# An attention and gated FFN kernel on eight cores: normed tokens transposed by TensorE, and the first loads of two stages issued one stage earlier

## The chip, the cores and the metric

One Trainium2 chip, all 8 NeuronCores. Each core computes one of the 8 sequences of the batch by itself; the cores share nothing but memory bandwidth. The metric is the device time in microseconds of the slowest core. A core has TensorE (PE, matmuls into PSUM, with its weight loads listed as PEld), VectorE (DVE), ScalarE (ACT), GpSimd (POOL) and the DMA queues of SyncE (SP) and POOL, which feed 16 DMA engines. The two queues' transfers run on the same 16 engines.

## The reference, cut to what matters

```python
# per core: x [2048 tokens, 2048], one of 8 sequences
xn = layernorm(x)
q, k, v = xn @ Wq, xn @ Wk, xn @ Wv     # 16 heads of 2*128; 4 groups of keys (2*128) and values (128)
q, k = rope(q), rope(k)
a1, a2 = softmax(causal(q1 @ k1.T)), softmax(causal(q2 @ k2.T))   # two maps a head
att = softmax(causal(a1 - lam * a2)) @ v
s = (rmsnorm(att) * w * (1 - lam_init)) @ Wo
h = square(relu(int8_quant(hadamard(xn)) @ ternary(W_up).T))
g = silu(int8_quant(hadamard(h)) @ ternary(W_down).T)
out = x + s * g
```

## The kernel before, in words

The program is a chain of blocks. A block ends when all its engines have ended, so each stage starts from a barrier.

**Front** (`_front`, L218 to L457). It goes over the tokens in 16 tiles of 128 rows, and over chunks `c` of 4 tiles (512 tokens). A tile `t` is loaded by POOL's queue (L242, into one of three `xt`, once the tile three before it is normed), its moments are taken on DVE (L405, L410), the deviation on ACT (L346), the normed tile `xnb` is written in bf16 on ACT (L353). SP's queue then transposes it by DMA (`turn_tiles`, L259) into `xn` [128, 16, 2048], in which features lie on partitions. From `xn`, PE takes the Hadamard transform of a chunk in 8 steps `k` (`hadamard`, L291: 16 matmuls of 128x512 in each, an upper half in `psB` and a lower half in `psL`); ACT copies the upper half out (L360), DVE forms sum and difference (`pair`, L427 and L428). After step 7 DVE takes the largest magnitude of the chunk (`largest`, L433, one instruction over 8192 columns); PE transposes it (L328), DVE makes the scale (L439 to L446), PE spreads it over the partitions (L335), DVE quantises (L453, four instructions) and ACT widens to bf16 (L373); SP stores the result (L277). PE also forms the values of each tile (`values`, L313: 16 matmuls), which ACT copies out (L366) and SP stores (L264).
The order on each engine is written out by hand. On PE, chunk 0's eight steps come first; then for each chunk `values` of two tiles, steps 0 and 1 of the next chunk, the transposition of the maximum, `values`, the scale's matmul, `values`, and steps 2 to 7 of the next chunk. On DVE, the moments of the next four tiles lie behind the pairs of steps 1, 3, 5 and 7. Two loads of weights lie in POOL's queue among the tiles: `wv` behind tile 3 (L245) and two `pw` (L249).

**Projections** (`_project`). 160 groups of 16 matmuls (L545) over `xn` give keys and queries, rotated on ACT and DVE and stored to memory by POOL's queue (L530). SP's queue streams the FFN weights through (`w32`, L512) to find their mean magnitude.

**Attention** (`_attention`). 256 steps `t` (head times query tile). PE: energies (L733, L737); ACT: first exponential (L769, up to 128x1024 in one instruction) and second (L780); DVE combines; SP's queue transposes the probabilities by DMA (L701, `PT<-P`) for PE's product with the values (L747). `P` has 4 buffers, so the second exponential of step t waits for the transposition of step t-4. SP starts the block with the loads of keys and values of groups 0 and 1 and of the queries of heads 0 and 1 (L674 to L682). POOL adds the causal mask to one block a step (L886), and moves FFN weights.

**Output projection** (`_wo`). 4 chunks of output columns by 16 token tiles, 16 matmuls each (L958). POOL's queue loads a chunk of `wo` in 4 pieces of 512 KB (L945), two chunks at the block's start. **FFN** (`_ffn`). Not touched.

## Time and profile before

| | us |
|---|---|
| median of 3 runs | 3235.55 (3234.87 to 3249.21) |
| the profiled execution, its own time | 3240.51 |
| its span on core 5, the slowest | 3239.0 (other cores from 3172.3) |
| front, to the first matmul of the projections, core 5 | 401.2 |
| projections, core 5, first to last matmul's start | 401.2 to 957.9 |
| attention, first energies to last values | 983.5 to 1921.5 |
| output projection | 1954.0 to 2176.1 |
| FFN | 2189.0 to the end |
| busy in the span: PE, DVE, ACT, POOL | 2614.9, 2061.1, 1609.2, 545.1 |

A row of a timeline gives start and duration in us, engine, line, operation, output<-input, shape and count, and in brackets the idle time of the engine just before it with what ended it. Waits give us in total, times, and the longest.

### The profile page before, as it was taken

What the parts mean: (1) busy time and instruction counts of PE and PEld (TensorE: products, weight loads), DVE (VectorE), ACT (ScalarE), POOL (GpSimd) and SP (SyncE); (2) the same over time, 40 slices, a digit from 0 to 9 for tenths busy, and PEclk for the clock granted to TensorE, in tenths of its full rate; (3) what the DMA queues carried; (4) which work ended last, traced back from release to release, by engine and by line L of the source; (5) the groups of instructions that cost most, each with busy time, mean ns of one, the idle gap of its engine ahead of it and who ended that gap; (6) DMA issues with size and microseconds to landing.
All of it is one profiled execution on the core that took longest, in us unless ns stands there. A gap on an engine that the chain in (4) does not pass through costs nothing. (4 is left out here: it accounts for less than half of the span.)

```text
span 3239.0 us, 43965 instructions; the slowest of 8 cores (3172.3 to 3239.0 us)
## 1 busy us (share of the span) xinstructions
PE 2614.9 (81%) x12736; PEld 1227.0 (38%) x12736; DVE 2061.1 (64%) x2945; ACT 1609.2 (50%) x3212; POOL 545.1 (17%) x673
## 2 busy tenths in 40 slices
PE   0456699999985666676666648989999999999998
PEld 0122244444432333343333323434444444444443
DVE  1455567776755888888888864542699826834920
ACT  1122244444437999999999961113334053153021
POOL 0000000000002333332333220000000410510333
PEclk9777899999996777777777769999999999999999
DMA  8976297777617778788786769963312522532444
GB/s 136 98 115 89 74 280 208 220 206 218 195 41 172 151 148 159 163 155 168 147 159 144 152 128 234 274 200 94 88 56 86 171 69 86 172 97 88 137 141 152
DMA packets 515676, 475.18 MB, mean 147 GB/s; under 512 B 376177, under 2 KB 417650, under 8 KB 498034
## 3 DMA queue, kind: packets, MB, share of 16 engines
q1 hardware_dynamic: 475042, 361.21, 46.3%
q0 software_dynamic: 40400, 111.16, 14.4%
q8 instruction: 108, 1.77, 0.2%
q14 instruction: 126, 1.03, 0.1%
HBM read 342.26 MB, written 73.40 MB: 128 GB/s over the span
## 5 line engine op out<-in xcount | busy, mean ns | idle before, releaser
L733 PE MATMUL psE<-kg,qh 128*128 128x512 bf16 (+3 forms) x1280 | 447.5, 453 | 306.1 <-ACT eb L769 277.3
L769 ACT ACTIVATE eb<-psE 128x1024 bf16<-128x1024 f32 (+7 forms) x768 | 606.0, 871 | 1.6 <-PE psE L737 1.0
L545 PE MATMUL psP<-xn,pw 128*128 128x512 bf16 x2560 | 556.1, 380 | 12.4 <-PEq L237 12.2
L1205 PE MATMUL psD<-dnw,K 128*128 128x512 fp8e4 x2048 | 453.7, 384 | 14.5 <-ACT gb L1266 8.7
L545 PEld LDWEIGHTS psP<-xn,pw 128*128 128x128 bf16 x2560 | 250.8, 98 | 316.7 <-issue 17.2
L1174 PE MATMUL psU<-fxq,upw 128*128 128x512 bf16 x1536 | 348.3, 380 | 12.5 <-DMA upw<-w_h 12.5
L780 ACT ACTIVATE P<-eb,R 128x128 bf16<-128x128 bf16 (+15 forms) x256 | 330.9, 1293 | 28.1 <-DMA PT<-P 23.0
L733 PEld LDWEIGHTS psE<-kg,qh 128*128 128x128 bf16 x1280 | 121.3, 113 | 519.6 <-issue 517.5
L1205 PEld LDWEIGHTS psD<-dnw,K 128*128 128x128 bf16 x2048 | 202.4, 99 | 266.3 <-issue 33.3
L1354 POOL TENSOR_TENSOR gb<-gb,fsx 128x512 f32<-128x512 f32 x64 | 93.4, 1460 | 964.7 <-ACT gb L1266 932.1
L1266 ACT ACTIVATE gb<-psD,beta 128x512 f32<-128x512 f32 x64 | 44.0, 687 | 414.2 <-PE psD L1205 345.2
L958 PE MATMUL psS<-wos,attT 128*128 128x512 bf16 x1024 | 222.5, 381 | 32.1 <-DMA wos<-wo 32.1
L747 PE MATMUL psA<-vg,PT 128*128 128x128 bf16 x2176 | 215.1, 259 | 26.3 <-DMA PT<-P 25.9
L1174 PEld LDWEIGHTS psU<-fxq,upw 128*128 128x128 fp8e4 x1536 | 150.4, 98 | 225.6 <-issue 66.8
L769 ACT ACTIVATION_READ_ACCUMULATOR eb<-psE 128x1 f32 x768 | 231.8, 307 | 0.0
L575 ACT COPY Xs<-psP 64x512 f32<-64x512 f32 x160 | 93.2, 582 | 278.0 <-DVE qkst L623 202.8
L1282 DVE TENSOR_TENSOR fW<-fW 128x1024 f32<-128x1024 f32 x28 | 34.3, 1225 | 296.7 <-ACT fW L1227 295.5
L826 DVE TENSOR_TENSOR eb<-eb 128x128 bf16<-128x128 bf16 (+15 forms) x256 | 192.0, 750 | 45.5 <-DVE eb L824 45.5
L1244 ACT ACTIVATE rb<-psU 128x512 f32<-128x512 f32 x128 | 76.5, 597 | 270.1 <-PE psU L1174 270.1
L886 POOL TENSOR_TENSOR eb<-eb,tri_s 128x128 bf16<-128x128 bf16 x256 | 158.4, 621 | 266.3 <-ACT eb L769 264.7
L747 PEld LDWEIGHTS psA<-vg,PT 128*128 128x128 bf16 x2176 | 178.2, 119 | 53.5 <-issue 46.7
L619 DVE TENSOR_TENSOR m1b<-psP,ctab 128x512 f32<-128x512 f32 x160 | 110.2, 689 | 132.0 <-ACT Xs L576 132.0
(154 smaller groups left out, 3699.3 us busy)
## 6 DMA issues: line engine op xcount, KB each, us to landing
w<-wffn SPq DMA_DIRECT2D x64, 1024.0 KB, 7.2
aw<-wffn POOLq DMA_DIRECT2D x64, 512.0 KB, 5.0
ow<-wffn SPq DMA_DIRECT2D x32, 1024.0 KB, 7.9
upw<-w_h SPq DMA_DIRECT2D x128, 256.0 KB, 2.6
dnw<-w_h SPq DMA_DIRECT2D x64, 512.0 KB, 4.2
pw<-wkq POOLq DMA_DIRECT2D x20, 1024.0 KB, 12.9
xt<-x POOLq DMA_DIRECT2D x16, 1024.0 KB, 21.9
qT_h<-qkst POOLq DMA_DIRECT2D x32, 512.0 KB, 3.8
```

Source lines behind the costliest of these rows:

```text
L545: op = e.matmul(psP[n % NP][:, :], wst[u % 3][:, ec, (i // 4) * 128:(i // 4 + 1) * 128], xn[:, ec, (i % 4) * 512:(i % 4 + 1) * 512], start ...
L619: e.tensor_mul(m1b[b][:, :], psP[n % NP][:, :], ctab[c][:, sl]).then_inc(m1d, 1)
L733: op = e.matmul(psE[u % 3][:, b4 * 128:(b4 + k) * 128], qp[:, c * T + qt * 128:c * T + (qt + 1) * 128], kp[:, col:col + k * 128], start=Tr ...
L747: op = e.matmul(psA[m % 2][:, q, :], PT[t % NP][:, kt, :], vg[gr % 2][:, kt * 128:(kt + 1) * 128], start=(kt == 0), stop=(kt == qt))
L769: e.activation(eb[c][t % (4 - c)][:, b * 128:(b + nb) * 128], psE[u % 3][:, 0:nb * 128], AF.Exp, scale=ISQ, accum_out=Za[:, a:a + 1]).then ...
L780: e.activation(P[r][:, 0:ks], eb[0][t % 4][:, 0:ks], AF.Exp, scale=R[:, 2 * r:2 * r + 1], accum_out=Z2[:, t % 16:t % 16 + 1]).then_inc(ysd, 1)
L826: e.tensor_add(e0[:, 0:ks], e0[:, 0:ks], e1[:, 0:ks]).then_inc(dif, 1)
L886: e.tensor_tensor(d, d, tri_s[:, :], AO.add).then_inc(dg, 1)
L958: op = e.matmul(psS[n % 4][:, :], attT[:, k * T + t * 128:k * T + (t + 1) * 128], wos[ch % 2][:, k, :], start=(k == 0), stop=(k == 15))
L1174: op = e.matmul(psU[n % 2][:, :], upw[n % 3][:, f, :], xqs[c][:, f, :], start=(f == 0), stop=(f == 15))
L1205: op = e.matmul(psD[i][:, :], K2[:, 8 * k8 + k, i * 128:(i + 1) * 128], dnw[n % 3][:, k, :], start=(k8 == 0 and k == 0), stop=(k8 == 3 and ...
L1354: e.tensor_tensor(gb[m % 2][:, :], gb[m % 2][:, :], sx[:, i, :], AO.mult).then_inc(pm, 1)
```

## The change

Four things change.

1. **Front.** The DMA transposes are gone. PE transposes each normed tile in two halves of 8 blocks of 128x128 (`turn`) into two PSUM tiles `psT` (bf16), and ACT copies each half of 128x1024 into `xn` (`evacuate`). To have the PSUM for it, `psV` goes from two buffers to one, and the transposed maximum and the spread scale share one (`psS`). The order of PE and ACT is written anew: the turns of the next chunk's tiles lie after steps 5 and 7, and after each of the first two `values`; ACT widens between the copies of the values, no longer behind all four. The load of `wv` moves from behind tile 3 to behind tile 5.
2. **Allocation.** `attT` and `xn` are one tensor; `kg0`, `vg0` and both `qh` exist from the projections on; the second keys and values lie in `pw`.
3. **Projections.** At the end of SP's queue, behind the 64 loads of `w32`, stand the loads of the first keys, values and two heads' queries, which attention's SP no longer issues. They wait for the first 20 stores of L530.
4. **Attention and output projection.** At step 206 POOL issues the loads of chunk 0 of `wo` into `kg0`, `vg0` and the spare half of `pw1`. The block of the output projection loads chunks 1 and 2 at its start, and chunk 3 later.

```diff
+        kvl, ql = ([sem(f"a_{n}{i}") for i in range(2)] for n in ("kvl", "ql"))
+        wol = [sem(f"o_wl{i}") for i in range(2)]
+        with ExitStack() as pk:
+            alloc = lambda st_, n, sh, ty: st_.enter_context(nc.sbuf_tensor(n, sh, ty))
+            attT = alloc(pk, "attT", [128, H * T], BF16)
+            xn = attT[:, :].rearrange("p (f t) -> p f t", f=16)
+            pw = [alloc(pk, f"pw{i}", [128, 16, 256], BF16) for i in range(2)]
             xload = [sem(f"n_ld{i}") for i in range(3)]
             wload = [sem(f"p_wl{i}") for i in range(3)]
             with ExitStack() as px:
-                xt = [px.enter_context(nc.sbuf_tensor(f"xt{i}", [128, 2048], F32))
-                      for i in range(3)]
+                xt = [alloc(px, f"xt{i}", [128, 2048], F32) for i in range(3)]
                 _lambda(nc, sem, dve, locals())
                 _front(nc, sem, dve, locals())
+            kg0 = alloc(pk, "kg0", [128, 2 * T], BF16)
+            vg0 = alloc(pk, "vg0", [128, T], BF16)
+            qh01 = [alloc(pk, f"qh{i}", [128, 2 * T], BF16) for i in range(2)]
             _project(nc, sem, dve, locals())
-        with ExitStack() as pa:
-            attT = pa.enter_context(nc.sbuf_tensor("attT", [128, H * T], BF16))
+            kg1 = pw[0][:, :, :].rearrange("p a b -> p (a b)")
+            vg1 = pw[1][:, 0:8, :].rearrange("p a b -> p (a b)")
+            wox = pw[1][:, 8:16, :].rearrange("p a b -> p (a b)")
             _attention(nc, sem, dve, attT, locals())
...
-        psL, psB, psV = ([pt(f"ps{n}{i}", [128, 512]) for i in range(2)] for n in "LBV")
-        psX, psR = pt("psNX", [128, 512]), pt("psNR", [128, 512])
+        psL, psB = ([pt(f"ps{n}{i}", [128, 512]) for i in range(2)] for n in "LB")
+        psT = [pt(f"psT{i}", [128, 8, 128], BF16) for i in range(2)]
+        psV, psS = pt("psV", [128, 512]), pt("psNS", [128, 512])
...
-                    if t == 3:
+                    if t == 5:
...
-                def turn_tiles(c):
-                    for t in range(4 * c, 4 * c + 4):
-                        e.wait_ge(xnd, t + 1)
-                        e.dma_start(out=xn[:, :, t * 128:(t + 1) * 128], in_=xnb[t % 3][:, :],
-                                    transpose=True).then_inc(tr[t % 3], 16)
-
                 def store_v(t):
                     e.wait_ge(ve, t + 1)
                     e.dma_start(out=v_h.rearrange("p (g k d) -> p g k d", g=KVH, k=16)[:, :, t, :],
                                 in_=vb[t % 4][:, :].rearrange("p (g d) -> p g d", g=KVH)
                                 ).then_inc(vst[t % 4], 16)
 
-                turn_tiles(0)
                 for c in range(4):
-                    if c < 3:
-                        turn_tiles(c + 1)
...
                     if k == 0:
-                        for t in range(4 * c, 4 * c + 4):
-                            e.wait_ge(tr[t % 3], 16 * (t // 3 + 1))
+                        e.wait_ge(xe, 8 * c + 8)
...
                 def values(t):
-                    e.wait_ge(tr[t % 3], 16 * (t // 3 + 1))
-                    if t >= 2:
-                        e.wait_ge(ve, t - 1)
+                    e.wait_ge(xe, 2 * t + 2)
+                    if t:
+                        e.wait_ge(ve, t)
                     for ec in range(16):
-                        op = e.matmul(psV[t % 2][:, :], xn[:, ec, t * 128:(t + 1) * 128],
+                        op = e.matmul(psV[:, :], xn[:, ec, t * 128:(t + 1) * 128],
                                       wvs[:, ec, :], start=(ec == 0), stop=(ec == 15))
                     op.then_inc(mv_, 1)
 
-                for k in range(8):
-                    hadamard(0, k)
-                e.wait_ge(wvl, 16)
+                def turn(t):
+                    e.wait_ge(xnd, t + 1)
+                    for i in range(2):
+                        n = 2 * t + i
+                        if n >= 2:
+                            e.wait_ge(xe, n - 1)
+                        for j in range(8):
+                            op = e.transpose(psT[i][:, j, :],
+                                             xnb[t % 3][:, (8 * i + j) * 128:(8 * i + j + 1) * 128],
+                                             g["idn_s"][:, :])
+                        op.then_inc(tp, 1)
+
+                for t in range(4):
+                    turn(t)
+                hadamard(0, 0)
+                hadamard(0, 1)
                 for c in range(4):
+                    for k in range(2, 8):
+                        hadamard(c, k)
+                        if c < 3 and k in (5, 7):
+                            turn(4 * c + 4 + (k - 5) // 2)
+                    if c == 0:
+                        e.wait_ge(wvl, 16)
                     values(4 * c)
+                    if c < 3:
+                        turn(4 * c + 6)
                     values(4 * c + 1)
                     if c < 3:
+                        turn(4 * c + 7)
                         hadamard(c + 1, 0)
-                        hadamard(c + 1, 1)
                     e.wait_ge(mxd, c + 1)
+                    if c:
+                        e.wait_ge(qd, 4 * c)
                     for i in range(4):
-                        op = e.transpose(psX[:, i * 128:(i + 1) * 128], mx[:, i * 128:(i + 1) * 128],
+                        op = e.transpose(psS[:, i * 128:(i + 1) * 128], mx[:, i * 128:(i + 1) * 128],
                                          g["idf_s"][:, :])
                     op.then_inc(mt, 1)
+                    if c < 3:
+                        hadamard(c + 1, 1)
+                    e.wait_ge(dgd, c + 1)
+                    e.matmul(psS[:, :], g["ones_s"][:, :], diag[:, :], start=True,
+                             stop=True).then_inc(rep, 1)
                     values(4 * c + 2)
-                    e.wait_ge(dgd, c + 1)
-                    if c:
-                        e.wait_ge(qd, 4 * c)
-                    e.matmul(psR[:, :], g["ones_s"][:, :], diag[:, :], start=True,
-                             stop=True).then_inc(rep, 1)
                     values(4 * c + 3)
-                    if c < 3:
-                        for k in range(2, 8):
-                            hadamard(c + 1, k)
...
-                        e.wait_ge(tr[t % 3], 16 * (t // 3))
+                        e.wait_ge(tp, 2 * (t - 2))
                     e.activation(xnb[t % 3][:, :], xt[t % 3][:, :], AF.Identity,
                                  bias=negmr[t % 2][:, :], scale=rstd[t % 2][:, :]).then_inc(xnd, 1)
+
+                def evacuate(t):
+                    for i in range(2):
+                        e.wait_ge(tp, 2 * t + i + 1)
+                        e.copy(out=xn[:, 8 * i:8 * i + 8, t * 128:(t + 1) * 128],
+                               in_=psT[i][:, :, :]).then_inc(xe, 1)
...
+                    if t:
+                        evacuate(t - 1)
+                evacuate(3)
+                upper(0)
+                upper(1)
                 for c in range(4):
-                    for k in range(0 if c == 0 else 2, 8):
+                    a = 4 * c + 4
+                    for k in range(2, 8):
                         upper(8 * c + k)
                         if c < 3:
-                            if k % 2 == 0 and k >= 2:
-                                deviation(4 * c + 3 + k // 2)
-                            if k % 2 and k >= 3:
-                                normalise(4 * c + 3 + k // 2)
+                            if k % 2 == 0:
+                                deviation(a + k // 2 - 1)
+                            else:
+                                normalise(a + k // 2 - 1)
+                            if k == 5:
+                                evacuate(a)
+                            if k == 7:
+                                evacuate(a + 1)
                     if c < 3:
-                        deviation(4 * c + 7)
-                        normalise(4 * c + 7)
+                        deviation(a + 3)
+                        normalise(a + 3)
                     value(4 * c)
+                    if c < 3:
+                        evacuate(a + 2)
                     value(4 * c + 1)
                     if c < 3:
+                        evacuate(a + 3)
                         upper(8 * c + 8)
                         upper(8 * c + 9)
+                    for q in range(2):
+                        widen(4 * c + q)
                     value(4 * c + 2)
+                    widen(4 * c + 2)
                     value(4 * c + 3)
-                    for q in range(4):
-                        widen(4 * c + q)
+                    widen(4 * c + 3)
...
+                for i in range(3):
+                    e.wait_ge(qst[i], 16 * len(range(i, 20, 3)))
+                kvl, ql = g["kvl"], g["ql"]
+                e.dma_start(out=g["kg0"][:, :], in_=kT_h[:, 0:2 * T]).then_inc(kvl[0], 16)
+                e.dma_start(out=g["vg0"][:, :], in_=g["v_h"][:, 0:T]).then_inc(kvl[0], 16)
+                for h in range(2):
+                    e.dma_start(out=g["qh01"][h][:, :],
+                                in_=qT_h[:, 2 * h * T:(2 * h + 2) * T]).then_inc(ql[h], 16)
...
-                keys_values(0)
-                queries(0)
-                queries(1)
                 keys_values(1)
...
+                    if s == 206:
+                        e.wait_ge(av, 192)
+                        for k, to in enumerate((kg[0][:, 0:T], kg[0][:, T:2 * T], vg[0][:, :],
+                                                g["wox"][:, :])):
+                            e.dma_start(out=to.rearrange("p (k c) -> p k c", k=4),
+                                        in_=g["wo"][4 * k * 128:(4 * k + 4) * 128, 0:512]
+                                        .rearrange("(k p) c -> p k c", p=128)
+                                        ).then_inc(g["wol"][0], 16)
...
+        first = [g["kg0"][:, 0:T], g["kg0"][:, T:2 * T], g["vg0"][:, :], g["wox"][:, :]]
+
+        def weights(ch, k):
+            if ch:
+                return wos[ch % 2][:, k, :]
+            return first[k // 4][:, (k % 4) * 512:(k % 4 + 1) * 512]
+
         with nc.Block() as blk:
             @blk.gpsimd
             def _(e):
-                for ch in range(4):
-                    if ch >= 2:
+                for ch in range(1, 4):
+                    if ch >= 3:
```

## Rows read from the trace of the kernel before

**Rows 1.** Spans and granted clock of the cores.

```profile
core 7: 3230.7 us, clock 0.893
```

**Rows 2.** Projections' matmuls, core 5, then core 7: count, ns min/median/max, first and last start.

```profile
L545 PE MATMUL psP<-xn,pw x2560: 376/379/631, 401.2 to 957.9; 128*128 128x512 bf16 x197
...
L545 PE MATMUL psP<-xn,pw x2560: 377/379/634, 386.8 to 943.5; 128*128 128x512 bf16 x197
```

**Rows 3.** Windows of the front: length, busy by engine, PE's granted clock, DMA share, GB/s.

```profile
30.00:87.00 57.00, 0.30 (x1) 0.13 (x2) 4.57 (x14) 7.44 (x7) 3.03 (x5) 1.00 1.10 147
121.00:170.00 49.00, 5.53 (x18) 1.95 (x17) 13.99 (x2) 3.05 (x4) 0.53 (x1) 0.56 1.22 98
```

**Rows 4.** Waits in the front.

```profile
PE psB L291 <- DMA xn<-xnb: 151.5, 4, 64.7
```

**Rows 5.** Timeline of the front's start.

```profile
31.18 0.53 POOL L242 DMA_DIRECT2D xt<-x  x1 [27.79 <-ACT xnb L353]
...
46.75 2.47 DVE L405 BATCH_NORM_STATS2 bst<-xt 128x6 f32<-128x512 f32 x4 [15.20 <-DMA xt<-x]
...
50.09 2.09 ACT L353 ACTIVATE xnb<-xt,negmr,rstd 128x2048 bf16<-128x2048 f32 x1 [16.16 <-DVE negmr L418]
...
86.70 3.31 PE L291 MATMUL psB<-xn,h128b_s 128*128 128x512 bf16 x8 [64.74 <-DMA xn<-xnb]
```

**Rows 6.** Timeline of DVE in the front: largest, quantise, pair, moments.

```profile
121.05 13.95 DVE L433 TENSOR_REDUCE nmx<-nW 128x512 f32<-128x8192 f32 x1
...
304.95 2.47 DVE L405 BATCH_NORM_STATS2 bst<-xt 128x6 f32<-128x512 f32 x4 [2.25 <-DMA xt<-x]
...
308.79 14.01 DVE L433 TENSOR_REDUCE nmx<-nW 128x512 f32<-128x8192 f32 x1
326.27 0.69 DVE L439 TENSOR_REDUCE m1c<-psNX 128x4 f32<-128x512 f32 x1 [3.47 <-PE psNX L328]
...
330.65 8.88 DVE L453 TENSOR_TENSOR nqi<-nW,psNR 128x2048 int8<-128x2048 f32 x4 [2.08 <-PE psNR L335]
...
344.88 0.69 DVE L427 TENSOR_TENSOR nW<-psL,hs 128x512 f32<-128x512 f32 x1 [2.63 <-PE psL L291]
...
364.01 13.95 DVE L433 TENSOR_REDUCE nmx<-nW 128x512 f32<-128x8192 f32 x1
379.30 0.69 DVE L439 TENSOR_REDUCE m1c<-psNX 128x4 f32<-128x512 f32 x1 [1.34 <-PE psNX L328]
...
385.70 8.88 DVE L453 TENSOR_TENSOR nqi<-nW,psNR 128x2048 int8<-128x2048 f32 x4 [4.09 <-PE psNR L335]
```

**Rows 7.** Timeline of ACT, end of the front.

```profile
389.60 7.29 ACT L373 CAST nqbf<-nqi 128x2048 bf16<-128x2048 int8 x4
```

**Rows 8.** Timeline at the start of attention.

```profile
970.44 0.33 SPq L674 DMA_DIRECT2D kg<-kT_h  x1
...
983.52 0.27 PE L733 MATMUL psE<-kg,qh 128*128 128x128 bf16 x1 [25.25 <-DMA qh<-qT_h]
```

**Rows 9.** Timeline at the start of the output projection.

```profile
1930.53 1.29 SPq L976 DMA_DIRECT2D ow<-wffn  x3
...
1954.03 21.32 PE L958 MATMUL psS<-wos,attT 128*128 128x512 bf16 x92 [32.11 <-DMA wos<-wo]
```

**Rows 10.** Timelines of PE and ACT: nearest to the new instructions.

```profile
269.34 3.62 PE L313 MATMUL psV<-pwv,xn 128*128 128x512 bf16 x16
...
1904.33 3.39 PE L747 MATMUL psA<-vg,PT 128*128 128x128 bf16 x55
...
997.55 1.07 ACT L769 ACTIVATE eb<-psE 128x1024 bf16<-128x1024 f32 x1
```

**Rows 11.** Landing of the first three loads of x; then DMA issues of the page.

```profile
DMA to landing us min/median/max: 8.3/11.2/13.5
...
xt<-x POOLq DMA_DIRECT2D x16, 1024.0 KB, 21.9
...
wos<-wo POOLq DMA_DIRECT2D x16, 512.0 KB, 20.2
```

**Rows 12.** Waits in attention.

```profile
ACT P L780 <- DMA PT<-P: 23.0, 23, 4.3
```

More of the change, by code:

```diff
@@ L365, in value @@
                         e.wait_ge(vst[t % 4], 16 * (t // 4))
-                    e.copy(out=vb[t % 4][:, :], in_=psV[t % 2][:, :]).then_inc(ve, 1)
+                    e.copy(out=vb[t % 4][:, :], in_=psV[:, :]).then_inc(ve, 1)
                 def widen(m):
@@ L924, in _wo @@
     mm, ev = sem("o_mm"), sem("o_ev")
-    wl = [sem(f"o_wl{i}") for i in range(2)]
+    wl = g["wol"]
     sto = [sem(f"o_st{i}") for i in range(4)]
```

19 lines of the change are left out of this document (7 added, 12 removed).

## The prediction, made before the changed kernel ran

> **What bounds the kernel now.** I read the spans of the cores first, then the waits of the front, then its windows and timelines, last the two other stage starts. From the projections' first matmul to the end all cores take nearly the same: core 5 2837.8 us (3239.0 less 401.2), core 7 2843.9 us (3230.7 less 386.8) [rows 1, 2]. What differs is the time at which the projections begin. So the front's length sets the slowest core. In it PE waits 151.5 us, in four waits, for the transposed tokens [rows 4]. While it waits, the DMA engines are full (share 1.10 and 1.22) and move only 147 and 98 GB/s, and DVE is nearly idle or in one reduction [rows 3]. Where no transposition is late, the bound is a loop through three engines, taken apart below. Attention begins 13.1 us after its block (970.44 to 983.52), waiting for queries [rows 8]; the output projection 23.5 us after its block (1930.53 to 1954.03), waiting for weights [rows 9].
>
> **Front, until the first Hadamard step.** Tile 3 is the last needed. Its load is issued at 31.18 and its moments begin at 46.75 [rows 5], 15.5 us, with two transpositions and the 2 MB of `wv` issued beside it. The first three loads of x land after 8.3, 11.2 and 13.5 us [rows 11]. With the transpositions and `wv` out of the way I take 10 us (bounds 8.3 and 15.5), so 41.2. From landing to the norm of tile 2 it is 3.3 us (46.75 to 50.09) [rows 5], so 44.5 to 46.6. Then ACT's new order counts: both halves of tile 1, norm of tile 3, tile 2, tile 3. No row has this copy. The nearest are a 1024-wide read of PSUM, 1.07 us, and the 2048-wide norm out of SBUF, 2.09 us (a half is 1.05) [rows 5, 10]; the bounds are 0.6 and 2.1, I take 1.0. That gives 48.6 for tile 1, 49.6 to 51.7 for the norm of tile 3 (1 us for its scale), 53.7 for tile 2 and, with tile 3's last half turned behind it, about 56. Before it was 86.70 [rows 5]. **Gain 30.7 us.**
>
> **PE's transpositions.** The nearest row is 55 matmuls of 128x128 in 3.39 us, 0.062 us each; the bound above is a 128x512 matmul, 0.216 us (16 in 3.62) [rows 10]. A tile has 16: 1.0 us, at most 3.5. I take 1.1. Per chunk four are added. One, behind step 5, is on the path; the others lie under the 14 us of `largest`, in which PE has two `values` (6.9 us), up to three turns (3.3) and one Hadamard step (3.5), 13.7 us in all. So this cover is just used up; at 3.5 us a turn it is gone and each chunk pays some 8 us. ACT's copies (8 us a chunk) fall into its idle time; ACT and PE both end the new step 0 just before `largest` does.
>
> **The chunks.** Let Q be the start of a chunk's first quantisation. First chunk: from the first step to `largest` it was 34.4 us (86.70 to 121.05) [rows 5, 6], plus 1.1 for the turn; `largest` 14.0; then 1.3 to the scale's reduction (364.01 + 13.95 to 379.30) and 4.4 to Q (326.27 to 330.65) [rows 6], 5.7 together. Q0 = 56.0 + 35.5 + 14.0 + 5.7 = 111.2. The period: from Q to the pair of step 2 it is 14.2 (330.65 to 344.88), to the end of step 7 19.0 (to 363.9), then a turn 1.1, the last moments and shift 3.8 (304.95 to 308.79, which no longer wait for x), `largest` 14.0, and 5.7 [rows 6]: 57.8. The last period has no turn and no moments: 52.9.
> The change adds two waits here. The second of the late `values` waits for the only `psV`: ACT copies it behind two widenings (2.2 us apart on DVE), so PE stands from about Q+3.2 to Q+7.1. Behind PE stand this `values` and steps 2 to 7. And the fourth widening needs the buffer of the first, whose store now stands in SP's queue behind the store of the fourth values: it ends near Q+17.1, not Q+11.2 (the four took 7.29 us from 389.60, Q3 385.70) [rows 6, 7], with the upper half of step 2 behind it on ACT. DVE then starts step 2 some 3.6 us late, but has 1 to 2 us of slack a step pair to catch up. PE's clock may also fall in the stand: one more cold stretch. I charge 2 us a period (bounds 0 and 7). Q1 = 171.0, Q2 = 230.8, Q3 = 285.7. The tail from Q3 to the projections was 15.5 us (401.2 less 385.70) and grows by 5.9 for the late widening: 21.4. The projections begin at 307.1, not 401.2. **Gain 94.1 us**, the 30.7 within it.
>
> **Projections and attention's start.** Four loads stand at the end of SP's queue, behind the last `w32`, so nothing waits behind them; the 20 stores that they need are long done. Attention's PE starts with the block: 13.1 us less 0.3. **Gain 12.8 us**; bounds 0 (if the loads are not there yet) and 13.1. The allocation and `kg1` in `pw0` cost nothing: that buffer is first wanted a quarter into attention.
>
> **Step 206.** Values of group 2 are done then, so POOL hardly waits; four issues put the mask of one tile about 2 us late. The four loads (a load of `wo` lands after 20.2 us, two chunks at once) [rows 11] run beside the DMA transpositions of the probabilities. ACT loses 23.0 us to those in all of attention, at most 4.3 at once [rows 12]. **Loss 3 us**, bounds 0 and 20 (the full landing).
>
> **Output projection.** PE starts with the block: 1954.03 less 1930.6. **Gain 23.4 us**, bounds 0 and 23.5. Late next is DVE's first ternary tile, for which SP holds the stores; four PSUM and four store buffers cover that, and chunks 1 and 2 have 55 us (16 tiles of 3.45) to land.
>
> **Sum.** Core 5: 94.1 + 12.8 - 3 + 23.4 = 127.3, span 3111.7. As all cores now have the same front, the core with the longest rest counts: core 7's is 6.1 longer [rows 1, 2]. 3117.8, and 1.5 around the span (3240.51 less 3239.0): **3119 us**, 121 below the profiled execution. That execution lies 5 above the median of the runs, which I put down to the front's varying length; it would go with it, so I take nothing off.
>
> **A rule that speaks against this.** In the front the engines are full at 98 GB/s while the transpositions run [rows 3]. The Trainium skill (Advanced Engine Details and Errata, X-Bar Transpose) states that on trn2 transposing DMAs are as fast as plain ones, at 350 to 400 GB/s. By that rule the queue's time belongs to the other loads, and taking out the transpositions frees little: rival 1. The rows at 98 GB/s don't agree with it.
>
> **Rivals.** (1) x stays late. All loads of x land after a median of 21.9 us [rows 11]. If this is their own time, tile 3 costs 5.5 us more, and the last tile of a chunk, loaded once the norm of step 3 ends (Q+20.7), comes at Q+42.6 where it is wanted at Q+34.3: 8.3 us in three chunks. 3119 + 5.5 + 25 = 3150. For it: the load beside `wv`. Against: the first three at 8.3 to 13.5. (2) The moved loads are given back: attention loses 20 us behind step 206 and its start gains nothing, as the queries' loads collide with the last `pw`: 3119 + 17 + 13 = 3149. For it: 20.2 us landings; against: the 4.3. (3) The other side: the transpositions don't hold PE at its full clock. PE was half idle before; the first matmuls after a wait start 0.42 us apart, not 0.216 [rows 5, 10]. At the low level a chunk needs 192 matmuls of 0.427 (82 us), 64 transpositions of 0.12 (8) and 2 for the scale, with waits 95 us: Q0 about 141 (`values`, turns and a step outlast `largest` by 10), projections at 141 + 3 x 95 + 21 = 447, 46 later than before. Less 33 for the other gains: 3254. It decides from projections later than 434. Against: the steps of chunk 3, mostly warm soon after a 5.6 us stand.
> The Trainium skill (TensorE: Matmul & The Clock Gate, PE-mode transpose) says that transposes don't count as busy for the clock gate, and gives about 275 ns for one. By it 16 take 4.4 us, and the clock could fall as in rival 3; no row here shows a bf16 transpose.
>
> **Chances.** Forecast 0.79, x late 0.08, loads given back 0.07, slower 0.06. The likeliest one's own range is 3098 (no stalls charged, core 5's rest) to 3140. The range 3095 to 3156 takes in rivals 1 and 2. About 0.5% (16 us) is what a measurement can tell: faster 0.93, within 0.02, slower 0.05.
>
> **What would show it.** First Hadamard step at 56, first quantisations at 111, 171, 231 and 286, projections at 307 on every core alike; a turn of 1.1 us; x landed before its moments; PE's granted clock in the chunks above 0.85; attention's first matmul under 1 us after its block; no wait above 6 us near step 206; no wait for `wo`. It is wrong if the projections begin after 340, if the cores still spread by over 20 us, or if either stage start keeps a wait above 5 us.

## Result and the profile after

The changed kernel's profiled execution took 3132.32 us, beside 3240.51 for the kernel before. Over the runs the ratio of the two is 0.9684, with a 95% interval of 0.9635 to 0.9733: 102 us of 3237, with bounds of 86 and 118. The forecast was 3119, in a range of 3095 to 3156. (The median of its four runs, 3180.68, can't be read as it stands: in some runs of most kernels one die has a lower granted clock, here in those of 3219 and 3288 us, so the times and ratios in this document go by the other runs, here 3132 and 3142.)

The spans of the cores, as in [rows 1]:

```profile
core: us from the first to the last instruction, mean granted TensorE clock
core 0: 3113.8 us, clock 0.904
...
core 2: 3105.1 us, clock 0.906
...
core 5: 3130.8 us, clock 0.911
```

They spread over 25.7 us now. To see where the time went, I cut each core's span at the first matmul of each stage. The table has means over the eight cores in us, each worked out from the first and last start of that stage's matmul line. "Attention" runs from its first matmul to the output projection's first matmul, so the wait at that border is in it. "Head 12" is the interval between the query loads that SP issues in heads 12 and 13 (on core 5 at 1588.70 and 1654.34), in which the loads of step 206 are issued.

| | before | after |
|---|---|---|
| front, until the projections' first matmul | 375.6 (334.4 to 401.2) | 303.5 (301.5 to 304.9) |
| projections | 555.6 | 559.7 |
| gap before attention | 25.2 | 12.9 |
| attention | 968.3 | 952.4 |
| head 12 within it | 58.5 | 65.6 |
| output projection | 222.6 | 224.3 |
| gap before the FFN | 14.4 | 14.6 |
| FFN to the end | 1051.2 | 1053.1 |
| span | 3212.9 | 3120.4 |

The mean core gained 92.5 us: 72.1 in the front, 12.3 and 15.9 at the two borders, less some 8 in three places. The slowest core gained 108.2, as it was the one with the longest front.

**Front.** The timeline of DVE and PE, core 5, at the places of [rows 5, 6] (start, length, engine, line, instruction, and in brackets the idle time before it and what ended it):

```profile
36.22 2.47 DVE L444 BATCH_NORM_STATS2 bst<-xt 128x6 f32<-128x512 f32 x4 [4.78 <-DMA xt<-x]
...
50.71 3.57 PE L290 MATMUL psB<-attT,h128b_s 128*128 128x512 bf16 x8 [1.25 <-ACT attT L377]
...
106.81 8.88 DVE L492 TENSOR_TENSOR nqi<-nW,psNS 128x2048 int8<-128x2048 f32 x4 [2.08 <-PE psNS L355]
...
133.45 1.06 PE L322 MATMUL psT<-idn_s,xnb 128*128 128x128 bf16 x16
...
166.04 8.88 DVE L492 TENSOR_TENSOR nqi<-nW,psNS 128x2048 int8<-128x2048 f32 x4 [2.08 <-PE psNS L355]
225.05 8.88 DVE L492 TENSOR_TENSOR nqi<-nW,psNS 128x2048 int8<-128x2048 f32 x4 [2.08 <-PE psNS L355]
281.18 8.88 DVE L492 TENSOR_TENSOR nqi<-nW,psNS 128x2048 int8<-128x2048 f32 x4 [2.37 <-PE psNS L355]
```

The last tile of x that the first step needs has landed at 36.22, the first Hadamard step starts at 50.71, and the quantisations start at 106.8, 166.0, 225.1 and 281.2: periods of 59.2, 59.0 and 56.1 us. A turn of one token tile is sixteen matmuls in 1.06 us. The windows of those chunks (length, busy us and instructions of each engine, PE's granted clock, DMA share, GB/s), against [rows 3]:

```profile
45.00:107.00 62.00, 53.53 (x281) 26.11 (x282) 37.85 (x53) 28.66 (x33) 3.40 (x6) 0.97 0.65 152
107.00:166.00 59.00, 48.66 (x263) 23.40 (x262) 46.38 (x56) 30.32 (x32) 2.86 (x5) 0.97 0.49 134
...
225.00:281.00 56.00, 40.55 (x167) 17.29 (x166) 34.87 (x28) 13.05 (x14) 0.00 (x0) 0.85 0.16 47
```

The DMA engines, full before, are now half idle. The wait of [rows 4] is gone; the loads of x land in 5.6 us (median) instead of 21.9 [rows 11]. What is left are small waits between three engines (waited for, us in total, times, longest):

```profile
PE psV L311 <- ACT vb L390: 24.3, 8, 3.9
DVE nW L466 <- ACT hs L384: 20.5, 5, 9.0
ACT nqbf L397 <- DMA xq_h<-nqbf: 16.4, 4, 4.3
```

The first is the stand of the late values, the second the pair of steps 2 and 3 that comes late behind it, the third the fourth widening behind the first one's store: the waits that the prediction named.

**Start of the projections.** PE's and DVE's timeline, core 3:

```profile
304.86 26.87 PE L592 MATMUL psP<-attT,pw 128*128 128x512 bf16 x112 [10.84 <-PEq L245]
334.94 10.35 PE L592 MATMUL psP<-attT,pw 128*128 128x512 bf16 x34 [3.21 <-DVE m1b L666]
...
331.91 2.29 DVE L634 TENSOR_REDUCE acc<-w 128x1 f32<-128x2048 f32 x1 [39.78 <-DMA w<-wffn]
```

A stall that was not there before: DVE stands 39.8 us for the first 1 MB of `w`, all seven PSUM buffers of PE fill, PE waits 3.2 us and starts again at a lower clock (granted 0.66 from 333 to 343). The other cores wait 2.0 to 3.4 us at this place, core 2 not at all. Before, core 3's PE ran through, though DVE waited 30.2 us for the same load.

**Attention.** Its first matmul comes 0.3 us behind the loads' issues at 875.58, where it took 13.1 in [rows 8]:

```profile
875.88 0.26 PE L775 MATMUL psE<-kg,qh 128*128 128x128 bf16 x1 [12.46 <-PEq L542]
...
1622.94 1.51 POOL L956 DMA_DIRECT2D kg<-wo  x2
1626.17 0.74 POOL L956 DMA_DIRECT2D vg<-wo  x1 [1.72 <-issue]
1626.90 0.76 POOL L956 DMA_DIRECT2D pw<-wo  x1
...
1645.30 0.40 ACT L822 ACTIVATE P<-eb,R 128x128 bf16<-128x128 bf16 x1 [5.27 <-DMA PT<-P]
```

Step 206 issues its four loads from 1622.94 on, and ACT then meets waits for the transposed probabilities. Over attention, against [rows 12]:

```profile
PE psA L789 <- DMA PT<-P: 36.9, 23, 5.3
ACT P L822 <- DMA PT<-P: 34.2, 30, 5.3
```

**Output projection.** No wait for its weights, against [rows 9]; DVE's first ternary tile is late by 10.7 us, as forecast, and nothing waits for it. But ACT now waits for the stores of its staging buffers, and PE twice for ACT; neither wait was there before:

```profile
1834.17 3.57 PE L1015 MATMUL psS<-kg,attT 128*128 128x512 bf16 x8 [8.81 <-PEq L712]
...
1841.66 1.29 DVE L1061 TENSOR_SCALAR owneg<-ow,thr 128x2048 fp8e4<-128x2048 f32 x1 [10.73 <-DMA ow<-wffn]
```

```profile
ACT sstg L1026 <- DMA s_h<-sstg: 77.1, 19, 7.3
PE psS L1015 <- ACT sstg L1026: 2.6, 2, 1.9
```

### The profile page after: what moved, and what is told of

Read it like the earlier page. It is cut to its first block and busy times, and to the rows that moved or that the text cites. A ratio compares the mean times of both kernels' runs of the same rounds, so it can differ in the third digit from the quotient of the medians.

```text
span 3130.8 us, 44547 instructions; the slowest of 8 cores (3105.1 to 3130.8 us)
## 1 busy us (share of the span) xinstructions
PE 2621.2 (84%) x12992; PEld 1236.8 (40%) x12992; DVE 2059.2 (66%) x2945; ACT 1638.3 (52%) x3244; POOL 541.4 (17%) x673
## 5 line engine op out<-in xcount | busy, mean ns | idle before, releaser
L592 PE MATMUL psP<-attT,pw 128*128 128x512 bf16 x2560 | 555.4, 380 | 13.6 <-PEq L245 10.9
L1262 PE MATMUL psD<-dnw,K 128*128 128x512 fp8e4 x2048 | 453.6, 384 | 14.4 <-ACT gb L1323 8.7
L592 PEld LDWEIGHTS psP<-attT,pw 128*128 128x128 bf16 x2560 | 250.7, 98 | 317.3 <-issue 17.5
L822 ACT ACTIVATE P<-eb,R 128x128 bf16<-128x128 bf16 (+15 forms) x256 | 332.7, 1300 | 38.3 <-DMA PT<-P 34.2
L775 PE MATMUL psE<-kg,qh 128*128 128x512 bf16 (+3 forms) x640 | 221.6, 447 | 154.7 <-ACT eb L811 140.7
L775 PE MATMUL psE<-pw,qh 128*128 128x512 bf16 (+3 forms) x640 | 216.7, 437 | 151.5 <-ACT eb L811 150.3
L1339 DVE TENSOR_TENSOR fW<-fW 128x1024 f32<-128x1024 f32 x28 | 34.3, 1225 | 303.8 <-ACT fW L1284 302.6
L1015 PE MATMUL psS<-wos,attT 128*128 128x512 bf16 x768 | 166.2, 379 | 2.6 <-ACT sstg L1026 2.6
L775 PEld LDWEIGHTS psE<-kg,qh 128*128 128x128 bf16 x640 | 59.0, 112 | 262.7 <-issue 260.9
L775 PEld LDWEIGHTS psE<-pw,qh 128*128 128x128 bf16 x640 | 58.9, 111 | 252.8 <-issue 251.2
## 6 DMA issues: line engine op xcount, KB each, us to landing
pw<-wkq POOLq DMA_DIRECT2D x20, 1024.0 KB, 14.4
```

Source lines behind the costliest of these rows:

```text
L592: op = e.matmul(psP[n % NP][:, :], wst[u % 3][:, ec, (i // 4) * 128:(i // 4 + 1) * 128], xn[:, ec, (i % 4) * 512:(i % 4 + 1) * 512], start ...
L775: op = e.matmul(psE[u % 3][:, b4 * 128:(b4 + k) * 128], qp[:, c * T + qt * 128:c * T + (qt + 1) * 128], kp[:, col:col + k * 128], start=Tr ...
L822: e.activation(P[r][:, 0:ks], eb[0][t % 4][:, 0:ks], AF.Exp, scale=R[:, 2 * r:2 * r + 1], accum_out=Z2[:, t % 16:t % 16 + 1]).then_inc(ysd, 1)
L1015: op = e.matmul(psS[n % 4][:, :], attT[:, k * T + t * 128:k * T + (t + 1) * 128], weights(ch, k), start=(k == 0), stop=(k == 15))
L1262: op = e.matmul(psD[i][:, :], K2[:, 8 * k8 + k, i * 128:(i + 1) * 128], dnw[n % 3][:, k, :], start=(k8 == 0 and k == 0), stop=(k8 == 3 and ...
```

## Experiments

Nine kernels were run. Their stage means, in us, worked out as those of the table above, which has before and after:

| | front | projections | gap | attention | head 12 | output proj. | gap | mean span |
|---|---|---|---|---|---|---|---|---|
| e1_front_alone | 302.6 | 559.3 | 27.4 | 968.0 | 58.0 | 223.3 | 14.4 | 3147.2 |
| e2_loads_alone | 372.2 | 555.6 | 12.9 | 950.9 | 64.9 | 222.8 | 14.0 | 3180.8 |
| e3_no_wo_ahead | 302.8 | 558.5 | 12.9 | 968.9 | 57.6 | 223.0 | 13.8 | 3133.2 |
| e6_bare_transposes | 349.8 | 556.0 | 25.2 | 966.5 | 57.9 | 222.8 | 14.5 | 3186.8 |
| e4_store_order | 298.7 | 559.9 | 12.8 | 952.1 | 65.7 | 224.9 | 14.0 | 3113.5 |
| e5_turn_twice | 307.9 | 558.4 | 12.9 | 951.5 | 65.5 | 224.1 | 14.3 | 3120.4 |
| e8_spread | 303.2 | 560.0 | 12.9 | 946.9 | 58.9 | 225.4 | 13.8 | 3114.9 |
| e7_orders_spread | 284.0 | 558.8 | 12.8 | 946.7 | 57.9 | 224.8 | 14.3 | 3094.6 |
| e9_later | 285.1 | 562.7 | 12.8 | 948.8 | 58.0 | 222.8 | 17.3 | 3103.3 |

### The front alone, and the loads alone

The first keeps only the new front; the loads of keys, values, queries and output weights stand where they stood:

```
-                e.dma_start(out=g["kg0"][:, :], in_=kT_h[:, 0:2 * T]).then_inc(kvl[0], 16)
-                e.dma_start(out=g["vg0"][:, :], in_=g["v_h"][:, 0:T]).then_inc(kvl[0], 16)
-                for h in range(2):
-                    e.dma_start(out=g["qh01"][h][:, :],
...
+                keys_values(0)
+                queries(0)
+                queries(1)
                 keys_values(1)
```

> The new front alone; keys, values, queries and the first output weights are loaded at the start of their own blocks, as before. Theory (the change came out 13 us above the forecast because the loads at step 206 cost attention some 7 us and because the cores, now in step, get their transfers later): the projections begin near 304 us on all cores; attention waits 12.8 us and the output projection 23 us more than in the changed kernel, head 12 to 13 is 7 us shorter, and the late landings stay (the FFN's first matmul over 13 us behind its predecessor's last, median landing of the FFN weights in attention near 6.0 us): 3132 + 12.8 + 23.4 - 7 = 3161 us. Rival (all of the 13 us comes from the loads that were moved and the tiles shared for them): those landings are as before (12.9 us and 5.0 us) and the time is 3151 us.

Measured: 3158.77 to 3162.75 us, ratio 0.976 (0.9741 to 0.9779). The time is the theory's, but the late landings did not stay: the FFN weights in attention land after 5.0 to 5.3 us (median; cores 1, 3, 5 and 7), as in the kernel before, which was the rival's sign.

The second has the front of before, and all the moved loads:

> The old front with its DMA transposes, and the three sets of loads issued ahead as in the changed kernel. Theory: the cores stay spread over some 60 us, so their transfers land as before; gain 12.8 + 23.4 less 7 at step 206: 3237 - 29 = 3208 us, FFN's start gap near 12.9 us. Rival (moved loads cost all of the 13 us, 17 with the 3 forecast at step 206): 3237 - 36 + 17 = 3218 us, and the FFN's start gap near 18 us here too.

Measured: 3212.65 to 3217.33 us, ratio 0.9929 (0.9911 to 0.9946).

The parts add up within what can be told: 2.4% and 0.71% make 3.1%, and the whole is 3.16%. The front is three quarters of the change. In the table each part shows mainly in its own stages. The front alone is within 2 us of its expectation. The loads alone are about 7 us above theirs, nearer to the rival's 3218; but from the projections' start to the end the mean core is 28.7 us shorter, just the theory's 29. The rest lies in which core ends last: with the old front the cores still differ by some 55 us there, and core 7, now the slowest, has a rest 10 us over the others' middle. Head 12 costs 6.4 us more with the old front too. The gap before the FFN, a sign in both expectations, decides nothing: it is 14.4 us on the mean core before, 14.6 in the changed kernel, and 14.4 and 14.0 here.

### The loads of the output weights

Everything as in the changed kernel, but the first output weights are loaded where they were, at the start of the output projection:

```
-                    if s == 206:
-                        e.wait_ge(av, 192)
...
```

> The changed kernel, but the first output weights are loaded at the start of the output projection. Theory: that block waits some 23 us again and head 12 to 13 takes 58 us instead of 65: 3132 + 23.4 - 7 = 3149 us. If the loads at step 206 cost nothing, 3155 us.

Measured: 3143.61 to 3145.13 us, ratio 0.9712 (0.9689 to 0.9736). Head 12 takes 57.6 us again, so its 7 to 8 us (7.1 against the kernel before, 8.0 against this one) are the price of step 206. Attention with the border is 16.5 us longer than in the changed kernel: the border's wait is back, less that price. In the totals the two kernels can hardly be told apart (0.9712 and 0.9684, whose intervals overlap); by stages this part of the change is worth 12.8 us of mean span.

### The transpositions by themselves

The kernel before with the DMA transpositions, but without what ran beside them: `wv` is loaded in a piece, the first projection weights in small pieces, the rest is filled with a constant. So it leaves out most of the values and of two weight tiles.

```
-                        e.dma_start(out=wvs[:, :, :].rearrange("p k c -> p (k c)"),
-                                    in_=wv[:, :], max_dma_last_dim=4096).then_inc(wvl, 16)
+                        e.dma_start(out=wvs[:, 0, :], in_=wv[:, 0:512]).then_inc(wvl, 16)
```

> The kernel before, with its DMA transposes, but the loads of the values' weights and of the two projection tiles cut to a small piece (the rest of these tiles is filled with a constant, so values and first keys are not the reference's). Theory (the transposes themselves fill the DMA engines): PE still waits over 100 us for the transposed tokens. Rival, the rule that transposing transfers are as fast as plain ones: without the other weights the wait falls from 151 us to under 40, as 2 MB a chunk at plain speed take some 8 us.

Measured: 3216.19 us, one run. On its slowest core, core 1, the wait of the front, the DMA issues (KB each, median us from issue to landing), and a window:

```profile
PE psB L294 <- DMA xn<-xnb: 126.3, 4, 48.2
```

```profile
xt<-x POOLq DMA_DIRECT2D x16, 1024.0 KB, 15.5
xn<-xnb SPq DMA_TRANSPOSE x16, 15.7
```

```profile
87.00:121.00 34.00, 20.66 (x96) 9.19 (x94) 28.85 (x32) 11.44 (x13) 2.66 (x5) 0.88 1.10 140
```

In the kernel before, the same core waited 150.7 us; a transposition landed there after 16.2 us, a load of x after 28.0. What was taken away is nearly all of 4 MB of weights; the 16 MB of x and the stores are still there. It took 24 of 150 us, and left the transpositions at 15.7. That x is not what holds them shows by queue, from 125 to 136 us on the same core: packets, MB moved, and the time that the packets took as a share of the 16 engines.

```profile
q1 hardware_dynamic: 1095, 0.28, 122.7%
q0 software_dynamic: 88, 0.47, 14.2%
```

SP's queue, which has only transpositions then, takes all of the engines' time and moves 0.28 MB in 11 us, an estimated 25 GB/s; POOL's queue with the load of x moves more in a ninth of the time. So the transpositions are slow by themselves, not in the queue of others. Loads of x beside them still land after 15.5 us, with the transpositions gone after 5.6. So the late x of rival 1 was not x's own time but the transpositions'.

### Each turn made twice

```
+                        for j in range(8):
+                            op = e.transpose(psT[i][:, j, :],
+                                             xnb[t % 3][:, (8 * i + j) * 128:(8 * i + j + 1) * 128],
+                                             g["idn_s"][:, :])
                         op.then_inc(tp, 1)
```

> The changed kernel with each turn by the tensor engine made twice (256 more transposes of 128x128; the result is the same). It measures what the turns cost where they stand. Theory (the turns lie beside the vector engine's work): two more turns a token make about 2 us more of tensor engine, all but the first token's and those behind which a Hadamard step waits is covered; the projections begin 2 to 8 us later than 301 to 305 us. Rival (each turn is on the path): 32 turns of about 1.1 us each, the projections 25 to 40 us later. The granted clock in the front tells besides whether more of such work changes it: the theory has it unchanged.

Measured: 3130.01 to 3144.53 us, ratio 0.9674 (0.9645 to 0.9703), in totals no change from 0.9684. The projections begin 4.4 us later on the mean core, within the theory, but unevenly: from 303.5 to 315.6, where the changed kernel had 301.5 to 304.9. Eight of the added turns lie ahead of the first quantisation, which is not later (106.6 on the mean core, 107.0 in the changed kernel). Four lie in each of the first two periods, 4.2 us of PE each time. Where PE's granted clock in the first period is 0.97 in both kernels (cores 2, 3 and 4), it grows by 0.3 to 0.7 us; on the four cores where it is now 0.94, by 1.8 to 2.4. The last period has no turn in it and grows most, by 2.8 us on the mean core. There too the clock differs: core 3's PE stands 3.88 us in both kernels, and behind it sixteen matmuls of the values take longer (changed kernel, then this one; granted 0.86 and 0.76 over the period's first 12 us):

```profile
235.16 5.17 PE L311 MATMUL psV<-pwv,attT 128*128 128x512 bf16 x16 [3.88 <-ACT vb L390]
```

```profile
231.79 6.46 PE L311 MATMUL psV<-pwv,attT 128*128 128x512 bf16 x16 [3.88 <-ACT vb L394]
```

So the turns leave room under their cover, and most of what this run lost goes with a lower clock, which the theory had unchanged. That the clock is the cause, and why it is lower, is not shown.

### The order of stores and widenings

Two kernels. One moves only the stores of the third and fourth values in SP's queue:

```
-                    for t in range(4 * c, 4 * c + 4):
-                        store_v(t)
+                    store_v(4 * c)
+                    store_v(4 * c + 1)
                     for q in range(4):
+                        if q >= 2:
+                            store_v(4 * c + q)
                         m = 4 * c + q
```

> The changed kernel with one edit: SyncE stores the third and fourth values of a chunk after the second token's product in the projections' front instead of ahead of all four, so that the first round trips of the widened products no longer queue behind the last values' store. Theory (the queue's order): in the changed kernel the chunks follow each other by 59.2, 59.0 and 56.1 us, of which the vector engine's own work is about 55, and SyncE stands for 30.25 us behind the last values' store; with the stores interleaved the periods come down to about 56 and the projections begin 5 to 12 us earlier on every core, so the time is 5 to 12 us below the changed kernel's. Rival (the vector engine and the scalar engine's own order bind): the stand only changes its name, the projections still begin at 301 to 305 us and the time is the changed kernel's within 2 us.

Measured: 3125.43 to 3129.39 us, ratio 0.9645 (0.9613 to 0.9678). The projections begin at 298.7, 4.8 us earlier; just below the range expected, and not told apart from the changed kernel by the totals. And the gain is not where the theory had it: the three periods fall by 1.6 us in all (58.2 to 60.1 for the first two, not 56), the time from the last quantisation to the projections by 2.9, from 21.6 to 18.7. The wait for `xq_h` is gone from core 5's list, but the stand of PE is not:

```profile
ACT vb L392 <- PE psV L313: 32.4, 9, 5.0
PE psV L313 <- ACT vb L392: 24.2, 8, 3.9
```

The other also lets ACT round the third values ahead of the second widening, so that `psV` comes free earlier, and spreads the loads of step 206:

```
-                    for q in range(2):
-                        widen(4 * c + q)
-                    value(4 * c + 2)
+                    widen(4 * c)
+                    value(4 * c + 2)
+                    widen(4 * c + 1)
                     widen(4 * c + 2)
...
+                        if q == 1:
+                            store_v(4 * c + 2)
+                        if q == 3:
+                            store_v(4 * c + 3)
                         m = 4 * c + q
...
-                    if s == 206:
+                    if s in (202, 218, 234, 250):
```

> The changed kernel with three edits: the scalar engine rounds the third token's values before it widens the second product (and so for the last), SyncE's stores follow that order, and the output weights' loads are spread as in the run e8_spread. Theory (orders bind the chunk's period, the loads' clump binds attention): the projections begin 8 to 15 us before 301 to 305 us, attention's head 12 takes 58 to 60 us, and the time is 10 to 20 us below the changed kernel's. Rival (the vector engine binds the front and the loads cost their share anywhere): within 3 us of the changed kernel.

Measured: ratio 0.9574 (0.9541 to 0.9607), the profiled execution 3100.94 us. That is outside the changed kernel's interval, and the shortest of all kernels here. On core 5, the quantisations in DVE's timeline, then a wait:

```profile
105.45 8.88 DVE L496 TENSOR_TENSOR nqi<-nW,psNS 128x2048 int8<-128x2048 f32 x4 [2.08 <-PE psNS L359]
160.69 8.88 DVE L496 TENSOR_TENSOR nqi<-nW,psNS 128x2048 int8<-128x2048 f32 x4 [2.07 <-PE psNS L359]
216.11 8.88 DVE L496 TENSOR_TENSOR nqi<-nW,psNS 128x2048 int8<-128x2048 f32 x4 [2.08 <-PE psNS L359]
267.39 8.88 DVE L496 TENSOR_TENSOR nqi<-nW,psNS 128x2048 int8<-128x2048 f32 x4 [2.37 <-PE psNS L359]
```

```profile
PE psV L315 <- ACT vb L394: 15.1, 8, 2.8
```

Periods of 55.2, 55.4 and 51.3 us, about 4 us under the changed kernel's each. The front is 19.5 us shorter on the mean core, more than the 8 to 15 expected: 12.7 in the three periods, 6.3 between the last quantisation and the projections (21.6 to 15.4), and 0.5 ahead of the first. The stores alone gave 4.8; the rest, 14.7, is for ACT's order together with the stores' that follow it. These two were not run apart.

### The four loads of step 206, one at a time

> The changed kernel with the four loads of the first output weights issued one at a time in attention, at steps 202, 218, 234 and 250, instead of four together at step 206. Theory (the four transfers of 512 KB together delay the transposes of P that the scalar engine and the tensor engine wait for): the interval between the query loads of head 12 and head 13 falls from 64 to 67 us to about 58 to 60, and the time is 3 to 7 us below the changed kernel's. Rival (each load costs the transposes its own share, wherever it stands): the interval falls, but the later heads take the same time more, and the time is the changed kernel's within 2 us.

The edit is the second part of the one above. Measured: ratio 0.9641 (0.9609 to 0.9673), the profiled execution 3127.36 us; the totals don't tell it from the changed kernel, the stages do. Head 12 is back at 58.9 us, and attention as a whole is 5.5 shorter, so most of the 7 us is really gone and not moved. Waits of core 5 in attention:

```profile
PE psA L789 <- DMA PT<-P: 29.5, 22, 4.7
ACT P L822 <- DMA PT<-P: 22.7, 21, 3.3
```

ACT's wait fell from 34.2 to 22.7 us, the value of [rows 12]. One core's waits vary, though: in e7_orders_spread, with the same spread loads, it is 29.3. From attention's first matmul to its last product with the values the mean core takes 935.6 us without the loads (e3_no_wo_ahead), 943.2 with four transfers of 512 KB in one place and 937.7 with the same four apart: 7 to 8 us against 2.

### Two later edits

The first stands in the projections, the second in POOL's loads of the output weights:

```
         def due(j):
-            return 9 * j // 4
+            return 9 * j // 4 + 3
...
                 for ch in range(1, 4):
-                    if ch >= 3:
+                    if ch >= 2:
```

> The kernel of the run e7_orders_spread with two more edits, each in a stage of its own: in the projections the sums of |w| stand three products later in the vector engine's and the scalar engine's order, and in the output projection the load of the third set of output weights waits for the first set's products instead of being issued together with the second's. Theory: at the projections' start the vector engine stands some 31 to 40 us for its first 1 MB of w, the PSUM buffers fill, and the tensor engine waits 2 to 3 us and starts again at the low clock; without it the projections take 555 to 556 us on every core instead of 557 to 561 (2 to 4 us). And eight loads of 512 KB issued at once slow the output projection's other transfers: with four, it takes 222 to 223 us on every core instead of 223 to 228, and ow lands in about 8 us instead of 10.5. Together the cores' mean span falls from 3094.6 by 3 to 6 us. Rival (both follow from the cores being in step, whoever issues what): the wait behind w goes but the projections stay at 557 to 561 us, the output projection stays at 223 to 228, and the spans stay within 2 us.

Measured: ratio 0.9695 (0.961 to 0.9781), the profiled execution 3129.87 us, above the 0.9574 of the kernel it was made from: a miss. On six cores the projections took 555.4 to 555.7 us, just as the theory had it, and PE's wait is gone. On cores 0 and 1 they took 584.2 and 584.4. No wait explains it. Core 0's windows of PE (length, busy, instructions, granted clock, DMA share, GB/s), then core 2's:

```profile
355.00:390.00 35.00, 34.73 (x132) 0.81 0.62 173
390.00:425.00 35.00, 34.73 (x132) 0.81 0.59 158
425.00:460.00 35.00, 34.82 (x137) 0.83 0.68 177
460.00:495.00 35.00, 34.79 (x160) 1.00 0.74 194
```

```profile
355.00:390.00 35.00, 35.00 (x164) 1.00 0.94 235
```

From about 300, 15 us into the stage, until about 457 core 0 has a granted clock of 0.81, steady even in windows of 2 us, between the two levels of 1.2 and 2.4 GHz; then 1.00. None of the cores of before, of after or of e7_orders_spread has such a stretch (0.97 to 0.99 over the stage's first 170 us). In two further runs of this kernel two cores have spans of 3088 to 3096 us and the six others 3112 to 3126, about the same step. So it comes often with it, but why is not shown. That the pause of 3 us for `w` had kept the clock up is a guess. Nor is the chip ruled out: e7_orders_spread ran on another one. The kernel before, run on this chip beside e9_later, took its usual 3235.57 to 3241.03 us.

The output projection did take 222.8 us on the mean core instead of 224.8, but the gap behind it grew from 14.3 to 17.3, and `ow` landed after 10.9 us on core 5 (10.5 in e7_orders_spread), not after 8. So the edit gave nothing on balance, and eight loads at once are not what makes `ow` late: e3_no_wo_ahead issues eight at once too, and has `ow` after 7.6 us.

## Why the prediction was right, and where not

Core 5's account against the prediction's: its span came out at 3130.8, not 3111.7, 19.1 us more. By terms: front 2.6 less; attention 8.2 more; and 13.5 more in places where the prediction had no term (projections 1.8, output projection 3.6, the gap behind it 5.2, FFN 2.8, the gap before attention 0.1).

- **What bounds it: right.** The front's length set the slowest core. It is now 301.5 to 304.9 on all cores (mean 303.5). e6_bare_transposes shows that the transpositions themselves were the cause.
- **Landing of x: too long.** 5.2 us (issue 31.05, landed 36.22), where 10 was taken with a lower bound of 8.3. The first three loads, from which the bound was read, all run while the kernel's constants come in. From landing to the first step it took 14.5 us, as worked out (14.8). First step at 50.7, not 56.
- **Turns and copies: right in size, the cover too tight.** 1.06 us against 1.1, and 1.01 for a copy of half a tile against 1.0. Of the four turns a chunk one was charged. The rest was said to use up its cover (13.7 of 14.0), but e5_turn_twice adds 4.2 us to a period for 0.3 to 0.7 at the same clock: there was room left.
- **Periods: right in sum.** 59.2, 59.0 and 56.1 against 59.8, 59.8 and 54.9; quantisations at 107, 166, 225 and 281 against 111, 171, 231 and 286; tail 23.3 against 21.4. The charge of 2 us for PE's stand and the late widening was low, as both orders changed take about 4 us off a period; and the loop without them was put 2.5 us too long, 57.8 where e7_orders_spread has 55.3. The two errors cancel, which is luck.
- **Start of attention: right.** 12.7 us on core 5 against 12.8.
- **Step 206: right mechanism, size off.** Charged at 3 us, bounds 0 and 20; it measured 7 to 8 on the mean core (head 12), is there in the four kernels that have it (64.9 to 65.7), and gone in the two without (57.6, 58.0). The prediction reasoned from the longest single wait [rows 12]; what came were many waits of up to 5.3 us, each small, in one head.
- **Output projection: right at its start.** The border's wait for the weights is gone; e3_no_wo_ahead has it back (16.5 us net of the price of step 206). That the store buffers cover the rest held less well: PE waits 2.6 us for ACT, and the stage is 3.6 us longer on core 5.
- **All cores the same from there on: missed.** The prediction carried core 7's rest over. Core 7's came out as its sum has it (2811.2 us, where 2843.9 less 33.2 is 2810.7), but core 5's is 2826.3, and core 5 is the slowest; the 6.1 us added for core 7 covered a third of core 5's 19.1 by luck. For one thing, the projections' start got a new stall (DVE behind `w`, 2 to 3 us, and as much again in clock), worth 4.1 us on the mean core. The projections take 558.4 to 560.0 in the seven kernels with the new front that keep the order of `w`, and 555.6 to 556.0 in the three with the old. With the sums of |w| three products later the stall is gone (e9_later: 555.5 on six cores). Why `w` is late is less sure. The likeliest reason is that all cores now load `w`, 1 MB each, at the same time: from SP's first issue to DVE's start on it it was 24.1 us on core 3, before 20.6. That is argued, not shown, as no kernel held the cores apart. The spans spread by 25.7 us, over the 20 that the prediction had called a sign of being wrong; but the fronts spread by 3.4, and the rest arises later: 5.7 in the projections, 9.6 in attention, 4.4 in the output projection, 4.8 in the gap behind it, 5.6 in the FFN. Attention had 8.8 before too.
- **The rivals.** x was not late (1). The moved loads were not given back (2), though a third of the feared 20 us came. PE's clock on core 5 was 0.97 in the chunks (3), on the others 0.91 to 1.00, and fell to 0.85 in the last, which has no turns to make. At the front's start, where PE stands between them, a turn takes 1.86 to 1.93 us.

The Trainium skill (Advanced Engine Details and Errata, X-Bar Transpose) has transposing DMAs as fast as plain ones. The trace does not agree: at a full DMA share 98 to 147 GB/s were moved in all, and in e6_bare_transposes the transposing queue took all of the engines' time for an estimated 25 GB/s. By its other rule (TensorE: Matmul & The Clock Gate, PE-mode transpose) a turn of sixteen would be an estimated 4.4 us, and the 14 us of `largest` would have been overrun by an estimated 10 us a chunk. The trace shows 1.06, and the granted clock stayed at 0.91 or above in the chunks with turns. Whether transposes alone would hold the clock up no run here shows, as other matmuls always stand beside them.

## What to carry to other kernels

If the DMA engines read as full and move little, look for transposing transfers. Here, moving them to a tensor engine that was waiting for them anyway cost 1.06 us a tile, most of it covered, and freed the queue for every other load. A load moved ahead into a stage that waits on short transfers is best issued in pieces, some steps apart, since four at once cost 7 to 8 us here and apart 2. When a wait is taken out of a chain of engines, go through the fixed orders behind it again: here that gave 19.5 us in the front, a fifth of what the change itself brought.

## What the hardware showed that I had not expected

A granted clock of 0.81 held for nearly 160 us on a tensor engine that was busy without a break, on two cores of eight, which cost each 29 us; the same matmuls on the six others had 1.00. And in the kernels whose cores begin the projections within 2 to 12 us of each other, these take 3 to 4 us longer than in those whose cores begin 55 to 67 us apart, with the same order of instructions on each core. That the starting together is the cause is not shown, as all of the first have the new front and all of the others the old.
